# Spreading softmax reciprocals over a four-head group: a VectorE copy and one transposition in place of eight ones-wide matmul passes

## The edit

VectorE makes the four reciprocals of a group one turn later than before, waits for its own result, and copies each 32 times into a new 128x128 tile. TensorE transposes that tile once. The copy out of PSUM goes to one buffer and no longer alternates between two. Two waits come with the single buffers.

```diff
--- before.py
+++ after.py
@@ -112,7 +112,9 @@
         row_sum = sb("row_sum", [P, UNITS])
 
         row_inv = row_sum
-        r_bc = sb("r_bc", [P, 2, P])
+        r_bc = sb("r_bc", [P, P])
+
+        r_wide = sb("r_wide", [P, G, HD])
         bn6 = sb("bn6", [P, NT, 6])
         mv = sb("mv", [P, NT, 2])
         var_e = sb("var_e", [P, 2, NT])
@@ -294,6 +296,7 @@
         pT_act = tally("pT_act", moves("A", 2 * UNITS))
         pT_dve = tally("pT_dve", moves("D", 2 * UNITS))
         rinv_done = tally("rinv_done", GROUPS)
+        rwide_done = tally("rwide_done", GROUPS)
         av = tally("av", GROUPS)
         r_bc_done = tally("r_bc_done", GROUPS)
         o_norm = tally("o_norm", GROUPS)
@@ -763,7 +766,9 @@
                     if n >= OUT_LAG and (n - OUT_LAG) % G == 0 and (n - OUT_LAG) // G < GROUPS:
                         g = (n - OUT_LAG) // G
                         act.wait_ge(av.sem, av.at(b, g + 1))
-                        nc.scalar.activation(r_bc[:, g % 2, :], rinv_ps, ACT.Copy)\
+                        if g >= 1:
+                            act.wait_ge(o_norm.sem, o_norm.at(b, g))
+                        nc.scalar.activation(r_bc, rinv_ps, ACT.Copy)\
                             .then_inc(r_bc_done.sem, 1)
 
                 def normalise(half):
@@ -991,11 +996,16 @@
                                 nc.vector.tensor_copy(pT[:, u % PT_SLOTS, k % 2 * TPH:(k % 2 + 1) * TPH, :],
                                                       pT_bank(k).rearrange("p (j i) -> p j i", j=TPH))\
                                     .then_inc(pT_dve.sem, 1)
-                    if n >= G + 1 and (n - G - 1) % G == 0 and (n - G - 1) // G < GROUPS:
-                        g = (n - G - 1) // G
+                    if n >= G + 2 and (n - G - 2) % G == 0 and (n - G - 2) // G < GROUPS:
+                        g = (n - G - 2) // G
                         dve.wait_ge(probs.sem, probs.at(b, G * g + G))
                         nc.vector.reciprocal(row_inv[:, G * g:G * g + G], row_sum[:, G * g:G * g + G])\
                             .then_inc(rinv_done.sem, 1)
+                        dve.wait_ge(rinv_done.sem, rinv_done.at(b, g + 1))
+                        if g >= 1:
+                            dve.wait_ge(av.sem, av.at(b, g))
+                        nc.vector.tensor_copy(r_wide, row_inv[:, G * g:G * (g + 1)].unsqueeze(2).to_broadcast([P, G, HD]))\
+                            .then_inc(rwide_done.sem, 1)
                     if 0 <= n - UNITS - LAG < EARLY_ADJ:
                         adjT_low(n - UNITS - LAG)
                     if n == UNITS + LAG:
@@ -1010,7 +1020,7 @@
                         if g == 0:
                             dve.wait_ge(out_stored.sem, out_stored.at(b, 0))
                         nc.vector.tensor_tensor(oT[:, hg, t * P:(t + 1) * P], out_ps,
-                                                r_bc[:, g % 2, :], ALU.mult).then_inc(o_norm.sem, 1)
+                                                r_bc, ALU.mult).then_inc(o_norm.sem, 1)
 
                 def normalise(l, half, kind, dst, done):
 
@@ -1311,12 +1321,8 @@
                                                  start=j == 0, stop=j == NT - 1)
                     if 0 <= g < GROUPS and step == len(AV_STEPS) - 1:
 
-                        pe.wait_ge(rinv_done.sem, rinv_done.at(b, g + 1))
-                        for r in range(G):
-                            u = G * g + r
-                            last = nc.tensor.matmul(rinv_ps[HD * r:HD * (r + 1), :],
-                                                    row_inv[:, u:u + 1].to_broadcast([P, HD]), ident,
-                                                    start=True, stop=True)
+                        pe.wait_ge(rwide_done.sem, rwide_done.at(b, g + 1))
+                        last = nc.tensor.transpose(rinv_ps, r_wide.rearrange("p g c -> p (g c)"), ident)
                         last.then_inc(av.sem, 1)
                     if LAG <= n < UNITS + LAG:
                         u = n - LAG
```

## What the kernel has to compute

```python
q = (h @ W_q.T).reshape(b, n, H, HD).transpose(0, 2, 1, 3)      # k, v alike; HD = 32
scores = einsum('bhid,bhjd->bhij', q, k) / math.sqrt(HD) + edge_bias
scores = where(adj_mask[:, None], scores, -inf)
attn = softmax(scores, axis=-1)
out = einsum('bhij,bhjd->bhid', attn, v)                        # divided by the row sums at the end
return out.transpose(0, 2, 1, 3).reshape(b, n, D) @ W_o.T
```

## Where the time went without the edit

| | |
|---|---|
| time, median of 3 runs | 4633.41 us (4633.41 to 4636.54) |
| the profiled execution, its own time | 4633.51 us |
| its span in the trace | 4631.7 us |
| TensorE (PE) busy | 4548.6 us, 98% |
| VectorE (DVE) busy | 3417.2 us, 74% |
| ScalarE (ACT) busy | 2870.7 us, 62% |
| GpSimd (POOL) busy | 2591.3 us, 56% |
| share of PE in the chain that ended last | 89% |
| busy from 100 to 140 us, within attention, of 40 us | PE 40.00, DVE 38.34, ACT 37.95, POOL 39.65 |
| granted TensorE clock from 100 to 140 us | 1.00 of full speed |

### One profiled run, no edit

How to read it: one execution, slowest core, us unless ns; L and a number is a source line. 1 busy time by engine, 2 the same in 40 slices (tenths; PEclk the granted TensorE clock), 3 DMA queues, 4 the chain that set the end, 5 groups by cost and what they waited for, 6 DMA issues and landing times.

```text
span 4631.7 us, 109967 instructions
## 1 busy us (share of the span) xinstructions
PE 4548.6 (98%) x43776; PEld 3832.7 (83%) x43776; DVE 3417.2 (74%) x6647; ACT 2870.7 (62%) x5895; POOL 2591.3 (56%) x2533
## 2 busy tenths in 40 slices
PE   7999999999999999999999999999999999999998
PEld 5888888888888888888888888888788887988887
DVE  6859677596876958769597695966859678596784
ACT  6739467394773837648386483855838558394682
POOL 6548275482844728447294572935629366392652
PEclk8999999999999999999999999999999999999999
DMA  5132041320413204132141321314213042230410
GB/s 161 58 91 88 10 140 49 92 88 10 142 47 101 79 16 141 42 101 81 27 133 38 109 80 39 118 33 117 72 47 115 29 121 68 54 112 24 126 54 10
DMA packets 199981, 354.47 MB, mean 77 GB/s; under 512 B 26416, under 2 KB 127536, under 8 KB 199472
## 3 DMA queue, kind: packets, MB, share of 16 engines
q1 hardware_dynamic: 199472, 347.45, 24.4%
HBM read 104.08 MB, written 16.78 MB: 26 GB/s over the span
## 4 chain that ended last, share of the span: by engine, by line
PE 89%; DVE 5%; SPq 2%; ACT 1%; POOL 1%; issue 1%; DMA 1%; DVEq 0%; ACTq 0%; POOLq 0%
PE psum L1332 21%; PE psum L1309 11%; PE psum L1204 10%; PE psum L1268 10%; PE psum L1205 10%; PE psum L1206 10%; PE psum L1371 5%; PE psum L1277 2%; PE psum L1232 2%; PE psum L1254 2%; PE psum L1395 2%; PE psum L1212 1%; PE psum L1412 1%; PE psum L1317 1%; SPq L407 1%
## 5 line engine op out<-in xcount | busy, mean ns | idle before, releaser
L970 DVE CUSTOM_DVE_ANT_0 row<-psum,row,we_neg 128x1024 f32<-128x1024 f32 x1024 | 1304.7, 1275 | 66.1 <-POOL row L599 40.5
L734 ACT ACTIVATE row<-row,neg_max 128x1024 f32<-128x1024 f32 x1024 | 1174.7, 1147 | 23.0 <-DVE neg_max L970 22.3
L1332 PE MATMUL psum<-ident,row 128*128 128x128 f32 x8192 | 1092.0, 277 | 18.2 <-ACT row L734 18.1
L1332 PEld LDWEIGHTS psum<-ident,row 128*128 128x128 f32 x8192 | 911.3, 140 | 206.6 <-issue 95.2
L599 POOL COPY row<-adj_sided 128x1024 f32 x784 | 795.6, 1040 | 151.1 <-PE psum L1332 143.2
L991 DVE COPY pT<-psum 128x512 f32<-128x512 f32 x1024 | 703.9, 687 | 110.9 <-PE psum L1332 110.2
L1268 PE MATMUL psum<-ks,qs 96*128 96x512 f32 x2048 | 730.5, 438 | 23.8 <-DMA qs<-q_lo 21.4
L749 ACT ACTIVATE pT<-psum 128x512 f32<-128x512 f32 x1024 | 599.9, 586 | 130.8 <-PE psum L1332 130.8
L1204 PE MATMUL psum<-z_lo,adjT_hi 128*128 128x256 f32 x2048 | 596.0, 291 | 0.0
L509 POOL TENSOR_SCALAR var_e<-mv 128x4 f32<-128x4 f32 x192 | 44.2, 230 | 958.0 <-DVE mv L943 951.4
L1206 PE MATMUL psum<-z_hi,adjT_lo 128*128 128x256 f32 x2048 | 579.7, 283 | 0.0
(11 more groups left out here) (155 smaller groups left out, 8137.7 us busy)
## 6 DMA issues: line engine op xcount, KB each, us to landing
row<-adj_sided SPq DMA_DIRECT2D x240, 512.0 KB, 3.0
adj_n<-in_adj_dram SPq DMA_DIRECT2D x64, 1024.0 KB, 7.3
x<-in_x_dram SPq DMA_DIRECT2D x32, 1024.0 KB, 6.0
ks<-k_hi SPq DMA_DIRECT2D x256, 128.0 KB, 2.6
qs<-q_hi SPq DMA_DIRECT2D x512, 64.0 KB, 2.5
ks<-k_lo SPq DMA_DIRECT2D x128, 128.0 KB, 2.6
qs<-q_lo SPq DMA_DIRECT2D x256, 64.0 KB, 2.1
out_dram<-y_out SPq DMA_DIRECT2D x32, 512.0 KB, 4.4
```

The costliest lines, as they stand in the source:

```text
L734: nc.scalar.activation(row[:, u % ROW_SLOTS, :], row[:, u % ROW_SLOTS, :], ACT.Exp, scale=-1.0, bias=neg_max[:, u:u + 1], accum_out=row_su ...
L970: nc.vector.tensor_tensor_reduce(row[:, n % ROW_SLOTS, :], score_pair(n), row[:, n % ROW_SLOTS, :], we_neg[:, n % H:n % H + 1], 3e38, ALU. ...
L1332: last = nc.tensor.transpose(pT_bank(k)[:, i * P:(i + 1) * P], row[:, u % ROW_SLOTS, j * P:(j + 1) * P], ident)
```

## Timing with the edit

Slower: a run takes 1.1% more time than it did.

The changed kernel takes 4688.16 us (median of 4 runs, 4679.56 to 4691.27) against 4634.17 us for the kernel before. The ratio is 1.011, with a 95% interval of 1.0098 to 1.0122: slower by 1.1%, some 54 us. The forecast was 4611 us.

A forecast was written before the change was run, and what follows sets the result against it. The prediction took TensorE to set attention's pace: 0.11 us gained per group, 28 us over 256 groups, less a quarter for late exps, about 22 us, giving 4611 us, with 4600 to 4630 holding it 8 times in 10.

The forecast's parts named there:

- The step that failed: VectorE's new 128x128 copy in attention: claimed to take at most the pitch of the 128x128 multiplication, 0.18 us.
- VectorE's room: VectorE's idle time for transpositions ahead of its PSUM copies: 110.2 us, 0.43 per group; 0.32 left with TensorE quicker.
- TensorE's gain: Attention, per group: one 0.11 us transposition replaces eight short matmul instructions of 0.22 us, gaining 0.11 us.
- the full sum: TensorE's 0.11 us per group over 256 groups, claimed to make 28 us before any deduction.
- Waiting for the reciprocal: VectorE waits for its reciprocal's end, 0.17 us long, where the next instruction started after 0.08: about 0.09 us more.
- the unheld pair: VectorE's reciprocal wait plus copy: estimated to add some 0.27 us per group, with a little for the semaphore.
- The reserve for a thin margin: A quarter off the gain, as in some groups a later exp makes TensorE wait; claimed to leave about 22 us.
- The rival outcome: VectorE's pair costs 0.5 us and sets the pace: 18 us slower, about 4651 us; slower by over 0.2%: 0.12.

## Afterwards

### Why the prediction was wrong

**The main cause.** VectorE's new 128x128 copy, from SBUF to SBUF, is held while most GpSimd instructions run, and in attention GpSimd is busy nearly all the time (39.65 of 40 us in the stretch from 100 to 140 us of the kernel before, 37.61 with the change). An unheld copy took 0.23 us, but the 256 copies took 163.3 us together, some 104 us more than that, one of them 3.46 us. The 66 that started between GpSimd's instructions were never held. With a reduction over an axis of length one in the copy's place, the same elements in and out, all 256 took 0.285 to 0.290 us and the kernel 4619.36 us in place of 4688.16. With the copy kept and GpSimd's instructions cut to an eighth in most of attention, the copies took some 68 us, and the change saved 24.7 us (4594.05 against 4618.73 us for the kernel before with the same cut) in place of costing 54. So the hold cost about 69 us, more than the 54 us net, as the rest of the change gains. The Trainium skill states the rule in "SBUF — State Buffer", section "Who interferes with whom": VectorE and GpSimd share one pair of ports, a single-source VectorE copy within SBUF can take both pairs, and whoever comes second is blocked until the other is done, while a reduction never contends. The traces agree, the end of the hold lying 0.07 to 0.10 us behind the end of a GpSimd instruction for 97 of the 113 copies over 0.3 us. They agree only in part for GpSimd's 3.65 us tensor-scalar instruction, which let the copies go after 1.1 us and held nothing that started 2.2 us into it; there the measurement decides. The traces show the hold and whom it waits for; the ports themselves are in no row.

**The step that failed.** The prediction priced the copy at no more than the pitch of the multiplication of the same shape, 0.18 us. That multiplication reads one operand from PSUM and was never held (0.256 to 0.293 us in all 256 groups); the copy has both ends in SBUF. In the 143 groups without a long hold the price was right: the copy lets the next instruction start after 0.16 us or so. But its mean length was 0.64 us, and the next instruction started 0.56 us behind it on average. No row that the sum used had GpSimd in it, although GpSimd was busy 39.65 of 40 us beside it.

**How a hold became time.** In the group at 108 us the copy was held 1.3 us, the maximum behind it came late, the exp waited 1.46 us for it, and TensorE's transpositions another 0.48 us for the exp. Over the kernel the exp's wait for the maximum went from 22.3 to 146.7 us. The prediction took VectorE's room as an average, its idle time for transposed pieces, 0.43 us per group. With the true price that average would have given the right side and roughly the size: the pair took 0.76 us where the reciprocal before had taken 0.08, so 0.68 us more, 0.25 us beyond the room, or some 64 us for 256 groups by this estimate, where 54 were lost. Nothing shows that the holds cost more for coming in lumps: with one wide reciprocal in the pair's place, 0.77 us in nearly every group alike, the kernel took 4692.81 us, 5 us more than with the held copies, whose mean was 0.76 us.

**What was right.** TensorE's gain: the eight short instructions and the transpositions behind them took 1.24 us, and the transposition with them takes 1.13 us, 0.11 us less, as forecast. With TensorE's side alone, VectorE's copy and its wait left out, the kernel took 4610.89 us, 24 us less than before, where 28 us was the full sum. Waiting for the reciprocal cost 0.12 us (the next instruction starts after 0.20 us in place of 0.08), where 0.09 was forecast, so the unheld pair adds 0.28 us per group against 0.27. The reserve for a thin margin, a quarter of 28 us (which leaves 21 us, not 22), came out between two measurements: with the unheld reduction, which adds 0.32 us per group, 15.5 us was gained, and with the copy kept and GpSimd's instructions cut 24.7 us. The later reciprocal and the single buffer cost nothing that was seen.

**The rival outcome** named a pair that costs 0.5 us in every group and a time of 4651 us. The side was right and the form wrong: the added cost was 0.28 us in many groups and up to 3.5 us in others, on average 0.68 us.

### What to carry to other kernels

Before giving VectorE an SBUF-to-SBUF copy, look at GpSimd's row over the same stretch: where GpSimd is busy, price the copy by the rest of GpSimd's instruction and not by its elements, or use a form that isn't held (here a reduction over an axis of length one, 0.29 us every time against 0.64 us on average). Read such an instruction's minimum, median and maximum, since a median of 0.232 us hid a mean of 0.64. Then set the mean, not the median, against the engine's average room: an addition of 0.32 us per group fitted into VectorE's 0.43 us and the change gained 15.5 us; additions of 0.68 us, in lumps, and 0.69 us, nearly the same in every group, did not fit and cost 54 and 58 us.

### What the runs showed of the hardware that was not expected

- The hold depends on GpSimd's instruction. Row copies and tensor-tensor instructions held the copy to their end. The 16 copies that started in the last 0.1 us of a tensor-tensor instruction, with a row copy close behind it, were held through the row copy as well (1.15 us with 0.09 us left), while 30 that started in the last 0.06 us of a row copy, with the next GpSimd instruction over half a microsecond away, took 0.23 us. The 3.65 us tensor-scalar instruction let go about 1.1 us after its start.
- VectorE's 1,024 copies from PSUM to SBUF were not held: 683 ns on average with the change, 687 before, and at most 694 with the change:

```profile
L996 DVE COPY pT<-psum x1024: 676/684/694, 58.5 to 4517.8; 128x512 f32<-128x512 f32 x171
```

- A reciprocal is dear by the element: 0.168 us for 128x4 (median of the kernel before) and 0.944 us for 128x128 (median of the wide reciprocal), which is (944 - 168) / 124 = 6.3 ns per further element of each partition, an estimate from two lengths. Making four and spreading them with the reduction took 4619.36 us, and making 128 took 4692.81.
